# Prologue as a fifth chain of the first part, odd streams on row strips 2 and 3 first, 373 constant products in the second part

### What does this kernel compute?

```python
x = x + _L0_attn_ref(_layernorm(x), ...)        # weights normalised by rows, 16 heads
x = x + _L0_xattn_ref(_layernorm(x), ctx, ctx, ...)
x = x + _L0_ffn_ref(_layernorm(x), ...)         # int weights / 127
x = x + _L1_attn_ref(_layernorm(x), ...)
x = x + _L1_xattn_ref(_layernorm(x), ctx, ctx, ..., P)
x = x + _L1_ffn_ref(_layernorm(x), ...)         # weights rounded to 4 bits in blocks of 32, activations to 16 bits over all tokens
x = x + _L2_attn_ref(...); x = x + _L2_xattn_ref(ctx, ...); x = x + _L2_ffn_ref(...)
x = x + _L3_attn_ref(...); x = x + _L3_xattn_ref(..., coords, coords, ...); x = x + _L3_ffn_ref(...)   # rotary angles of coords
```

### Which lines change?

- There is no prologue with its barrier any more. Only the memsets stay ahead (`pool_zeros`, `vector_zeros`). What the prologue did is a generator for each engine (`vector_ready`, `pool_ready`, `tensor_ready`, `scalar_ready`), chain 4 of the first part; the constant products are chain 5. The streams wait for what they need of it by semaphore, in their first round alone. Chain 4 uses the PSUM banks of stream 3, which starts once those are free.
- The loads are split and put in another order, and the context is normalised in place in the tile that will hold its transposed form.
- `tensor_pairs`, used in L0 cross and L1 attention, hands over after each q instead of after each pair of strips, and odd streams take strips 2 and 3 first, even ones 0 and 1.
- The lists of turns of the first part are new on all engines; its constant products are 139 instead of 55, 49 of them in one row near the start.
- In the second part 373 constant products are left of 456, and TensorE's list leaves out as many steps of their chain; the other turns there are the same.

```diff
-        S.dma_start(ctok, ctx_in.rearrange("(t p) d -> p t d", p=P)).then_inc(ctx_there, 16)
-        S.dma_start(CC[:, :], const_d).then_inc(cc_there, 16)
-        S.dma_start(raw, raw_d).then_inc(raw_there, 16)
-        S.dma_start(intw, intw_d).then_inc(intw_there, 16)
-        S.dma_start(WA, aw_d).then_inc(wa_there, 16)
+        S.dma_start(XT[:, 0:4 * P], raw_d[:, 0:4 * P]).then_inc(w4_there, 16)
+        S.dma_start(CC[:, 0:LESS], const_d[:, 0:LESS]).then_inc(cc_there, 16)
+        S.dma_start(X[:, 0:NT // 2, :], xd[:, 0:NT // 2, :]).then_inc(x_there[0], 16)
+        S.dma_start(WA[:, 0:WB], aw_d[:, 0:WB]).then_inc(wa_there, 16)
+        S.dma_start(ctok, ctx_in.rearrange("(t p) d -> p t d", p=P)).then_inc(ctx_there, 16)
+        S.dma_start(CC[:, LESS:NCONST], const_d[:, LESS:NCONST]).then_inc(less_there, 16)
+        S.dma_start(L0F.bitcast(I32), intw_d.rearrange("p (w d) -> p w d", d=P)).then_inc(intw_there, 16)
+        S.dma_start(WA[:, WB:NAW], aw_d[:, WB:NAW]).then_inc(wb_there, 16)
         S.dma_start(fs, coords.rearrange("(t p) c -> p t c", p=P)).then_inc(fs_there, 16)
-        S.dma_start(X[:, :, :], x.rearrange("(t p) d -> p t d", p=P)).then_inc(x_there, 16)
+        S.dma_start(XT[:, 4 * P:13 * P], raw_d[:, 4 * P:13 * P]).then_inc(w9_there, 16)
+        S.dma_start(X[:, NT // 2:NT, :], xd[:, NT // 2:NT, :]).then_inc(x_there[1], 16)
...
+        SPARE = [PS[1][:, n, :] for n in (2, 3)]
+
+        def tensor_ready():
+            p, a, v = main.pe, main.act, main.dve
+            T.wait_ge(cc_there, 16)
+            T.wait_ge(*v.at("l0a.weights"))
+            for w in range(4):
+                m = T.transpose(SPARE[0][:, w * P:(w + 1) * P], sq4[:, w, :], ident)
+            m.then_inc(*p.up("l0a.weights_t"))
+            yield
+            T.wait_ge(ctx_there, 16)
+            for k in range(4):
+                if k:
+                    T.wait_ge(*a.at(f"ctx.columns{k - 2}" if k > 1 else "l0a.copied"))
+                for j in range(4):
+                    m = T.transpose(SPARE[1 - k % 2][:, j * P:(j + 1) * P], ctok[:, 4 * k + j, :], ident)
+                m.then_inc(*p.up(f"ctx.columns{k}"))
+                yield
...
-        vector_prologue()
-        pool_prologue()
-        tensor_prologue()
-        tensor_idle(3, 6)
-        scalar_prologue()
-        all_done()
...
+        def strip_order(st):
+            return (2, 3, 0, 1) if st.s % 2 else (0, 1, 2, 3)
...
-            strips = [(r, slice(32 * r, 32 * r + 32)) for r in range(GR)]
-            for pair in (strips[0:2], strips[2:4]):
-                if pair[0][0]:
-                    yield
-                    T.wait_ge(*st.dve.at(f"{k}.most1"))
+            strips = [(r, slice(32 * r, 32 * r + 32)) for r in strip_order(st)]
+            for half in range(2):
+                pair = strips[2 * half:2 * half + 2]
+                if half:
+                    T.wait_ge(*st.dve.at(f"{k}.most{strips[1][0]}"))
                 for q in range(SQ):
                     for r, rows in pair:
                         m = T.matmul(ps[:, r % 2, q * P:(q + 1) * P], lhsT=qm[rows, q, :, :], rhs=km[rows, q, :, :],
                                      start=True, stop=True)
                         if q == SQ - 1:
                             m.then_inc(*st.pe.up(f"{k}.scores{r}"))
-            yield
-            T.wait_ge(*st.dve.at(f"{k}.most3"))
+                    yield
+            T.wait_ge(*st.dve.at(f"{k}.most{strips[3][0]}"))
...
-        FILL_A = ("0444444444440001555555555555226666666660000333311111111")
+        FILL_A = ("011116666666666666666666666666666666666666666666666666000000000000000002222222111111112133333333"
+            "3333330000000000000000111244441300000000000")
...
+        pool_zeros()
+        vector_zeros()
+        for engine, part, ready in (("tensor", tensor_part_a, tensor_ready), ("scalar", scalar_part_a, scalar_ready),
+                                    ("vector", vector_part_a, vector_ready), ("pool", pool_part_a, pool_ready)):
             fill = [tensor_fill(FILL_A)] if engine == "tensor" else []
-            take_turns([part(st) for st in quartet] + fill, TURNS_A[engine])
+            take_turns([part(st) for st in quartet] + [ready()] + fill, TURNS_A[engine])
...
-        FILL_C = ("000000000000000000000000001112200334444400000000000000000000000000000000000000000000000000000000"
+        FILL_C = ("000000000000000000000000113344440000000000000000000000000000000000000000000000000000000011147751"
```

More of the change, by code:

```diff
@@ L290, in decoder @@
[L290 to L297, removed]
@@ L370, in vector_prologue @@
                             ALU.mult).then_inc(*v.up())
+            yield
             V.wait_ge(*v.now())
             V.tensor_tensor(sq4, w4, bc(SM[:, 20:24], 2, P), ALU.mult).then_inc(*v.up("l0a.weights"))
+            yield
+            V.wait_ge(cc_there, 16)
+            vector_masks(0, wa, "L0x", False)
+            yield
             V.wait_ge(intw_there, 16)
-            iw = intw.rearrange("p (w d) -> p w d", d=P)
-            V.tensor_scalar(L0F[:, :, :], iw, float(np.float32(1.0 / 127.0)), None, ALU.mult).then_inc(*v.up())
+            V.tensor_scalar(L0F[:, :, :], L0F.bitcast(I32), float(np.float32(1.0 / 127.0)), None, ALU.mult).then_inc(*v.up())
+            yield
+            V.wait_ge(*v.now())
+            V.tensor_scalar(L0F[:, 6:9, :], L0F[:, 6:9, :], 0.5, None, ALU.mult).then_inc(*v.up("l0f.weights"))
+            yield
+            V.wait_ge(wb_there, 16)
+            vector_masks(8, wa, "L1a", True)
+            yield
+            V.wait_ge(ctx_there, 16)
+            for t in range(NT):
+                V.bn_stats(bn6[:, t, :], ctok[:, t, :]).then_inc(*v.up())
+                if t % 4 == 3:
+                    yield
+            V.wait_ge(*v.now())
+            for t in range(NT):
+                V.bn_aggr(mv2[:, t, :], bn6[:, t, :]).then_inc(*v.up("ctx.var" if t == NT - 1 else None))
+                if t % 8 == 7:
+                    yield
             V.wait_ge(fs_there, 16)
@@ L407, in pool_prologue, with tensor_idle, first, pool_zeros @@
+        def tensor_idle(b, n):
+            for _ in range(n):
+                T.matmul(bank[b], lhsT=ident, rhs=CC[:, 0:512], start=True, stop=True)
+        def first(st):
+            return st.round == "a0"
+        def pool_zeros():
+            g = main.pool
             for st in quartet:
@@ L421, in pool_prologue @@
[L421 to L448, removed]
@@ L478, in tensor_idle, with vector_zeros @@
-        def tensor_idle(b, n):
-            for _ in range(n):
-                T.matmul(bank[b], lhsT=ident, rhs=CC[:, 0:512], start=True, stop=True)
-        vector_prologue()
-        pool_prologue()
-        tensor_prologue()
-        tensor_idle(3, 6)
-        scalar_prologue()
-        all_done()
+            g.also("zeroed")
+        def vector_zeros():
+            V.memset(SM[:, :], 0.0).then_inc(*main.dve.up("cleared"))
+            V.wait_ge(*main.dve.now())
         def vector_norm(st, k, free=None):
@@ L516, in pool_norm @@
             yield
+            if k == "L0a" and first(st):
+                G.wait_ge(cc_there, 16)
             G.wait_ge(*g.now())
@@ L532, in tensor_norm @@
             yield
+            if k == "L0a":
+                if first(st):
+                    T.wait_ge(cc_there, 16)
+                if st.s == 3:
+                    T.wait_ge(*main.act.at("l1f.copied2" if first(st) else "ctx.columns7"))
             T.wait_ge(*st.dve.at(f"{k}.xn1"))
@@ L620, in tensor_weigh @@
                                  start=True, stop=True)
-            if r == GR - 1:
+            if last is None and r == GR - 1 or last:
                 m.then_inc(*st.pe.up(f"{k}.weighed"))
@@ L766, in tensor_queries @@
             if own:
+                if first(st):
+                    T.wait_ge(wb_there, 16)
                 yield from keys()
@@ L798, in tensor_pairs @@
             T.wait_ge(*st.act.at(f"{k}.most"))
-            for pair in (strips[0:2], strips[2:4]):
-                if pair[0][0]:
-                    yield
-                    T.wait_ge(*st.act.at(f"{k}.exps1"))
+            if first(st):
+                T.wait_ge(less_there, 16)
+            for half in range(2):
+                pair = strips[2 * half:2 * half + 2]
+                if half:
+                    T.wait_ge(*st.act.at(f"{k}.exps{strips[1][0]}"))
                 for q in range(SQ):
@@ L828, in keys @@
             def keys():
+                if first(st):
+                    A.wait_ge(*main.dve.at(f"{k}.masks"))
+                    A.wait_ge(*main.pool.at("zeroed"))
                 A.wait_ge(*st.pe.at(f"{k}.values"))
@@ L862, in vector_heads @@
             yield from vector_norm(st, k)
+            if first(st):
+                V.wait_ge(*main.dve.at(f"{k}.masks"))
+                V.wait_ge(*main.pool.at("zeroed"))
             V.wait_ge(*st.pe.at(f"{k}.qk"))
@@ L1023, in pool_attention @@
             yield from pool_norm(st, k)
```

(8 more changed lines are left out.)

234 lines of the change are left out of this document (141 added, 93 removed), and 159 rows, old and new, of tables (TURNS_A, TURNS_C).

### What does the profiler show before the change?

How to read it: one execution, slowest core, us unless ns; L and a number is a source line. 1 busy time by engine, 2 the same in 40 slices (tenths; PEclk the granted TensorE clock), 3 DMA queues, 4 the chain that set the end, 5 groups by cost and what they waited for, 6 DMA issues and landing times.

```text
span 1443.7 us, 42932 instructions
## 1 busy us (share of the span) xinstructions
PE 1360.3 (94%) x18654; PEld 1196.1 (83%) x18654; DVE 996.8 (69%) x2959; ACT 681.3 (47%) x1735; POOL 138.8 (10%) x299
## 2 busy tenths in 40 slices
PE   4799998999986799999999999999999999999997
PEld 3688887888843599889889989889989988988986
DVE  5966799867869554567795456877466778546776
ACT  4444563346649437533337623345743343753332
POOL 3111112111110010100110000011010010010000
PEclk9999999999997879999999999999999999999999
DMA  4000000000041100000000000000000000000001
GB/s 157 2 2 2 3 3 1 3 1 3 3 191 36 75 2 2 1 3 3 2 2 1 1 3 3 2 2 2 1 2 3 2 2 2 1 1 3 3 2 30
DMA packets 6526, 20.33 MB, mean 14 GB/s; under 512 B 2241, under 2 KB 4289, under 8 KB 5697
## 3 DMA queue, kind: packets, MB, share of 16 engines
q1 hardware_dynamic: 6336, 17.58, 3.4%
HBM read 16.53 MB, written 1.05 MB: 12 GB/s over the span
## 4 chain that ended last, share of the span: by engine, by line
PE 52%; DVE 8%; ACT 4%; issue 1%; POOL 1%; DVEq 0%
PE PS L2105 6%; PE PS L2232 6%; PE PS L526 4%; PE PS L1830 4%; PE PS L1862 3%; PE PS L1851 3%; PE PS L1817 3%; PE PS L2115 3%; PE PS L619 2%; ACT AR L1880 2%; PE PS L1842 2%; PE PS L2564 1%; PE PS L2573 1%; PE PS L1714 1%; DVE X L2635 1%
## 5 line engine op out<-in xcount | busy, mean ns | idle before, releaser
L526 PE MATMUL PS<-CC 128*128 128x128 f32 x1022 | 143.1, 285 | 0.0
L526 PEld LDWEIGHTS PS<-CC 128*128 128x128 f32 x1022 | 130.4, 198 | 3.7 <-issue 1.0
L2232 PE MATMUL PS<-AR,PA 64*64 64x256 f32 (+44 forms) x2624 | 110.3, 302 | 0.2 <-issue 0.2
L1880 ACT ACTIVATE AR<-PS,SC 128x128 f32<-128x128 f32 x256 | 90.9, 378 | 39.3 <-DVE SC L1908 39.3
L2105 PEld LDWEIGHTS PS<-AR 64*64 64x64 f32 x3072 | 102.0, 136 | 6.2 <-issue 2.5
L2105 PE MATMUL PS<-AR 64*64 64x32 f32 (+1 forms) x3072 | 104.2, 220 | 0.3 <-DVE AR L2420 0.2
L515 POOL TENSOR_SCALAR SC<-mv 128x2 f32<-128x2 f32 x64 | 13.4, 210 | 825.3 <-DVE mv L501 799.8
L2232 PEld LDWEIGHTS PS<-AR,PA 64*64 64x64 f32 x2624 | 86.2, 135 | 7.2 <-issue 3.2
L1905 DVE TENSOR_REDUCE SC<-PS 128x4 f32<-128x512 f32 x64 | 44.1, 690 | 57.2 <-PE PS L1830 57.2
L1830 PE MATMUL PS<-kvt,AR 128*128 128x128 f32 x512 | 68.9, 279 | 1.3 <-ACT AR L1875 1.2
L1830 PEld LDWEIGHTS PS<-kvt,AR 128*128 128x128 f32 x512 | 63.2, 191 | 6.5 <-ACT AR L1875 5.2
(11 more groups left out here) (552 smaller groups left out, 3329.4 us busy)
## 6 DMA issues: line engine op xcount, KB each, us to landing
WC<-in_cw SPq DMA_DIRECT2D x1, 5438.5 KB, 15.8
PA<-in_fd SPq DMA_DIRECT2D x1, 2624.0 KB, 9.4
PA<-in_stat SPq DMA_DIRECT2D x2, 1280.0 KB, 12.2
CC<-in_const SPq DMA_DIRECT2D x1, 1065.0 KB, 8.1
out<-X SPq DMA_DIRECT2D x1, 1024.0 KB, 5.2
PA<-in_aw SPq DMA_DIRECT2D x1, 975.0 KB, 11.5
AR<-in_raw SPq DMA_DIRECT2D x1, 832.0 KB, 8.2
AR<-in_intw SPq DMA_DIRECT2D x1, 576.0 KB, 9.1
```

The costliest lines, as they stand in the source:

```text
L526: T.matmul(bank[int(b)][:, 0:P], lhsT=ident, rhs=CC[:, 0:P], start=True, stop=True)
L1880: A.activation(d.blocks[:, h, :], d.bank[:, h * P:(h + 1) * P], ACT.Exp, scale=D2 ** -0.5, bias=d.most[:, h:h + 1], accum_out=d.total[:, h ...
L2232: m = T.matmul(out_[:, :, first:SEQ], lhsT=FD[rows, tap:tap + 64], rhs=d.vp[rows, :, first + 1 - shift:SEQ + 1 - shift], start=starts, sto ...
```

### How long did it take before?

| | us |
|---|---|
| median of three runs | 1444.05 |
| the profiled execution's own time | 1445.04 |
| its span in the trace | 1443.7 |
| TensorE matmul busy | 1360.3 (94%) |
| TensorE weight load busy | 1196.1 (83%) |
| VectorE busy | 996.8 (69%) |
| ScalarE busy | 681.3 (47%) |
| GpSimd busy | 138.8 (10%) |
| mean granted TensorE clock | 0.974 |

### What did the forecast say?

The prediction took TensorE to bound the kernel where the change acts. Its terms, 14 (prologue) + 20 (strips) + 12 (constant products) = 46 us, gave 1398 us, expected between 1374 and 1420 us.

### Faster or slower?

The edit saved 1.1% of the run time.

The changed kernel takes 1427.81 us (median of four runs, 1419.78 to 1434.56) against 1444.36 us before; the ratio is 0.9892, with a 95% interval of 0.9846 to 0.9939. In two later sessions it took 1422.87 us against 1441.63 us (0.9879, 0.9848 to 0.9910) and 1427.3 us against 1441.3 us (0.9895, 0.9861 to 0.9928). The gain is 14 to 19 us, clear of the noise, and 30 to 41% of the forecast 46 us. Its own times lie wider apart than those of before.

What follows compares the result with a forecast made beforehand.

Steps and rivals of the forecast that it cites:

- 83 constant products that leave the second part: Second part: 83 of 456 constant products leave TensorE's queue, 23 us of its time; 12 us counted, since some only fill waits.
- the first term, the prologue: Start of the first part: prologue taken into it, so it can begin some 19 us earlier; 14 us of that kept.
- The strips, the largest term: First part, score pairs' matmuls: two units on four different strips pass at about twice the rate; 20 us taken.
- The clock, named in the forecast as a risk: Second part: thinner work lets the clock fall to about 0.80 for 300 us, costing some 65 us, about 1462 us; slower 0.04.

### Why was the prediction wrong?

The forecast was 1398 us, a gain of 46 us, and between 1374 and 1420 us. Measured were 1427.8 us in the first session, 16.6 us less than before, and gains of 14 to 19 us in three sessions. The direction was right; the size was not. In what follows, "at full clock" means the time multiplied by the mean granted clock of TensorE, an estimate of what a kernel would take had its clock not fallen: 1409 us for the kernel before and 1385 us for the changed one.

The main cause: the step that failed most plainly is the 12 us counted for 83 constant products that leave the second part. They gave nothing: with all of them put back into the changed kernel it took 1422.1 us instead of 1422.9. The rest of the gap is 4 to 11 us that the clock, held fixed in the sum, took back; 5 us by which the first term, the prologue, was too large; and 2 to 5 us for constant products that the change adds to the first part and the sum left out. The strips, the largest term, were right.

**The strips, forecast 20 us: right.** The step was that pairs of units on four different strips pass at 0.11 us per four matmul records instead of 0.22 us. From the start of each of these 1536 records to TensorE's next start, summed, it was 93.8 us before and is 74.1 to 76.3 us in three profiles of the changed kernel. With all streams put on the same two strips first it is 97.9 us, and the kernel takes 1449.9 instead of 1422.9 us. Without the part that is clock that is 17 us, and 19 us where the prologue was kept apart. What the forecast did not say is that the order of strips does nothing alone: in the kernel before, with its own lists of turns, it gave a ratio of 1.0038 (1.0013 to 1.0063), since units hardly ever meet there.

**The prologue, forecast 14 us: 8 to 10 us at full clock.** The step was that the first part can begin 19 us earlier and keeps 14 us of it. The first attention's outputs do come 13.5 us earlier (up to 17 in other profiles), but 4 us or more of the lead are lost on the way to the end. Where they go was not found. VectorE, which looks full from 20 to 50 us, was not what held the start: with some 7 us of its prologue work left out the kernel took 1423.0 us, and the first outputs came at the same times. That a busy engine paces a stretch has to be tried before it is believed.

**The 83 constant products taken from the second part, forecast 12 us: nothing.** The step was "I count 12 us" of 23 us, a guess that half of them were queue time. With 456 products in the changed kernel it took 1422.1 us, with 373 in the kernel before 1439.8 us at a ratio of 0.9999 (0.9980 to 1.0017). TensorE's busy time in the second part fell by 15 us between two profiles of the changed kernel, with 456 and with 373 products, and its idle time rose by 16 us. In an in-order queue that is 98% busy and has products of constants put into it, the busy share says nothing of how long it would wait without them. The products hide the waits. Doubling the 373 that are left (73 us slower in all; 60.7 us in the second part, for 71.2 us more of TensorE's busy time) shows that others in the same list are not free. Leaving them all out was 45 us slower, as the clock fell to 0.913.

**The constant products added to the first part, not in the sum: 2 to 5 us against.** The forecast took 83 products out of TensorE's queue in the second part and did not count that the lists send 139 in the first part instead of 55, 49 of the new ones in one row at the start and 35 spread over the part. The price of the 49 was not settled: without them the kernel took 1424.0 us. Added to the kernel before, 35 cost 5 us (2 us at full clock); 30 taken from the changed kernel gave 2 to 3 us. With the old prologue and the same strips for all, the new lists of the first part with these products give 1413 us at full clock against 1409 us, and the first part takes 401.0 us at full clock, just as long as with the old lists and 35 products more. So the new order of turns is about even by itself. These are small differences of estimates: their sign is likely and their size is not settled.

**The clock, named in the forecast as a risk, of another kind: 4 to 11 us against.** The forecast's risk was a clock of 0.80 for 300 us of the second part. That did not come with 373 products. In the two sessions that list it for both kernels the mean granted clock went from 0.977 to 0.973 and from 0.978 to 0.970. At full clock the two kernels are 23 and 25 us apart, and the times 19 and 14 us. In the three profiles of the changed kernel the first part loses 10.2, 15.4 and 10.2 us to the clock, where two of the same first part of before lose 3.4 and 8.5 us; the second part loses 7.8, 6.1 and 4.5 us, no more than before (19.5 and 6.9 us). But the slowest executions, 1434 us at 0.964, left no profile, so it is not shown where those lose it. With the strips and new turns and the old prologue, ten of twelve runs had a clock near 0.961 and took 1449 us, more than before, and two had 0.973 and took 1434 us; at full clock that kernel is 15 us faster than before. Which property of the new order brings the clock down was not found. TensorE was busy in all of 140 to 148 us in two executions of the changed kernel, at full clock in one and at 0.50 to 0.71 in the other. More products did not hold it either: with those of the first part doubled the clock was 0.974.

Put together at full clock: -18 (strips), -9 (prologue), +4 (the added products and the new turns) and about 0 (second part) make -23 us. The first three come from a chain of kernels that leads from the one before to the changed one, so it is no proof of them that their sum fits; measured apart from it are that the second part gives nothing and that the strips' records take 18 to 20 us less of TensorE's queue (93.8 against 74.1 to 76.3 us). The clock takes back 4 to 11 us, and 14 to 19 us are left. The forecast's range failed by its two missing terms, by the guess on the products and by the size of the prologue's term.

### What carries over to other kernels?

Where a queue is filled with products that nobody reads, its busy share is no measure of what its removal brings; take some away in one run, double them in another, and price them from those. Read every time with the mean granted clock beside it: time x clock shrank the spread of one kernel's 23 runs from 10.5 to 5.3 us, and it told apart what a change did from what the clock did with it. When a forecast counts instructions that leave one place, it has to count those that arrive in another. Changes that are tuned together (an order of strips, a list of turns, the start) may have no price each in time; with the new lists of turns, the strips alone gave 1449.5 us and the earlier start alone 1449.9 us, both no better than the 1441 us of before, and together they gave 1423 us.

### What was not expected of the hardware?

- The granted clock falls at different places in executions of the same program, with TensorE busy: 13.5 us lay between two runs of the changed kernel, and their clocks were 0.978 and 0.970.
- Without the constant products of the first part the mean clock fell from 0.973 to 0.948 and the kernel took 22 us more, without those of the second part it fell to 0.913 and took 45 us more, though TensorE had less to do. Its idle time in the part grew from 21.5 to 48.4 us and from 39.6 to 114.6 us. The Trainium skill, in "TensorE: Matmul & The Clock Gate", Part 1, says that the array has a half and a full clock rate and that idling brings the half one; these two runs agree. By that page a TensorE that stays busy keeps the full rate, and two executions of the changed kernel do not agree with it: from 140 to 148 us TensorE is busy all the time in both, by the modelled ends, and one has the clock at 1.00 and the other at 0.71 and 0.50, after 20 us (120 to 140) with 19.98 us busy.
- Two units on the same strips, interleaved, run at the rate of one unit (0.22 us per four matmul records), and on different strips at twice that (0.11 us), with the same lists of turns.
